# A decoder stack whose first gated layer opens with one plain pair, with token sums from copies and output scales by a root

## The edit

Layer M's blocks become 2|4|4|4 tiles instead of 4|3|3|4, so that two more tiles go by seven products. ScalarE keeps a float32 copy of the transposed tokens (`x_half`) from the banks; VectorE makes the four token sums from these copies with one subtraction each per half, instead of from the hi and lo parts. The order of the opening is changed on ScalarE, VectorE and GpSimd, and the split of the attention's weights (`mix_rest`) moves behind M's second block. The output's scales come from a square root on ScalarE, a reciprocal and one step of refinement, in place of an integer guess and two steps.

```diff
-    blocks = [Block("M", 0, 4, False), Block("M", 4, 3, False), Block("M", 7, 3, False), Block("M", 10, 4, True),
+    blocks = [Block("M", 0, 2, False), Block("M", 2, 4, False), Block("M", 6, 4, False), Block("M", 10, 4, True),
...
+OPENING = {"M": 2, "F": 4}
...
@@ gpsimd
-                    if p == 0 and b.pending is not None and b.pending.layer == "SSD":
-                        mix_rest()
-                    if p == 1:
-                        prepare(b.layer, 4)
-                        prepare(b.layer, 5)
+                    if p == b.straight // 2 - 1:
+                        if p == 0:
+                            wait(pool, "xn_done", b.norm0)
+                        prepare(b.layer, b.straight)
                         for i in range(2):
                             split_lo(b, i)
...
+                        if b.layer == "M" and b.first == OPENING["M"]:
+                            mix_rest()
...
+                    if b.opening:
+                        rest_of(b.layer, b.straight)
                     for i in range(2, 4) if b.opening else ():
                         split_lo(b, i)
                     if b.opening:
-                        rest_of(b.layer, 4)
-                        rest_of(b.layer, 5)
-                        prepare(b.layer, 6)
+                        prepare(b.layer, b.straight + 1)
+                        rest_of(b.layer, b.straight + 1)
+                        prepare(b.layer, b.straight + 2)
@@ scalar
+            def keep(j, tile, bk):
+
+                act.wait_ge(S["xT_lo_done"], j + 1)
+                copy(x_half[tile // 4][:, :, tok(tile % 4)], bank[bk][:, :].rearrange("p (k n) -> p k n", k=KD), "x_kept")
...
+            def root(i):
+
+                n = (len(OUT_GROUPS[i - 1]) if i else 0) + (len(OUT_GROUPS[i]) if i < len(OUT_GROUPS) else 0)
+                act.wait_ge(S["dve_scale"], ROW_SCALES + i + 1)
+                act.activation(rt[:, 0:n], ve[:, 0:n], ACT.Sqrt, scale=-1.0).then_inc(S["act_scale"], 1)
...
                 if b.opening:
+                    sum_hi(b, 1)
+                    sum_hi(b, 2)
                     for i in range(2, 4):
                         split_hi(b, i)
                     sum_hi(b, 4)
+                    hi_up(b.layer, b.straight + 1)
+                    hi_sums(b.layer, b.straight + 1)
+                    sum_hi(b, 3)
                 if b.moe:
+                    act.preload_act_table(ACT.Sqrt)
@@ vector
+            def finish_root(m, i, shifted):
+
+                y, v, w = ry[:, 0:m], ve[:, 0:m], rt[:, 0:m]
+                dve.wait_ge(S["act_scale"], ROW_SCALES + i + 1)
+                link(dve.reciprocal(y, w))
+                link(dve.tensor_tensor(w, y, y, ALU.mult))
+                link(dve.tensor_tensor(w, w, v, ALU.mult))
+                link(dve.scalar_tensor_tensor(out=y, in0=w, scalar=3.0, in1=y, op0=ALU.add, op1=ALU.mult))
...
+            def x_sums(b, half):
+
+                wait(dve, "x_kept", b.norm0 - (0 if half else NT // 2))
+                even, odd = (x_half[half][:, :, :].rearrange("p k (q e n) -> p k e q n", q=2, e=2)[:, :, e] for e in range(2))
+                one, two, three, four = (quarters(x[:, :, :])[:, :, 2 * half:2 * half + 2, :] for x in part)
+                done = 2 * (b.layer == "F") + half + 1
+                dve.tensor_tensor(one, odd[:, 0:2], even[:, 0:2], ALU.subtract).then_inc(S["xs_sum1"], 1)
+                dve.wait_ge(S["xs_sum1"], done)
+                dve.tensor_tensor(two, odd[:, 2:4], one, ALU.subtract).then_inc(S["xs_sum2"], 1)
+                dve.tensor_tensor(three, odd[:, 2:4], odd[:, 0:2], ALU.subtract)
+                dve.wait_ge(S["xs_sum2"], done)
+                dve.tensor_tensor(four, even[:, 2:4], two, ALU.subtract).then_inc(S["xs_sum4"], 1)
...
+                last = p == b.straight // 2 - 1
+                if last and p:
+                    for half in range(2):
+                        x_sums(b, half)
                 product(b, g, 0, 2 * p, 0)
                 if pending is not None:
                     evac_pending(pending)
+                if last and not p:
+                    x_sums(b, 0)
                 product(b, g + 1, 1, 2 * p + 1, 0)
+                lo_down(b, p)
+                if last and not p:
+                    x_sums(b, 1)
+                product(b, g + 2, 0, 2 * p, 1)
+                product(b, g + 3, 1, 2 * p + 1, 1)
+                if last:
                     x_rest(b, 1)
                     x_rest(b, 2)
...
                         down_mid(b, tile, tile % 2)
-                        if tile == 0:
-                            x_fourth(b)
+                        if tile == 1:
+                            x_rest(b, 4)
                         if tile == 3:
-                            x_rest(b, 4)
+                            x_rest(b, 3)
@@ tensor
                 pe.wait_ge(S["xn_done"], j + 1)
                 wait(pe, "xT_lo_done", j - 1 if evacuated is None else evacuated)
+                wait(pe, "x_kept", j - 1 if evacuated is None else evacuated)
```

More of the change, by code:

```diff
@@ L52 @@
 BATCH = 4
+ROW_SCALES = T // P // BATCH
 MASKED = -1e30
@@ L186, in sevens @@
 def sevens(layer, tile):
-    return layer in "MF" and tile >= 4
+    return layer in "MF" and tile >= OPENING[layer]
 def seven_use(layer, tile):
     slot = tile % 2
-    return tile // 2 - 2 if layer == "M" else 5 + tile // 2 - 2
+    return tile // 2 - 1 if layer == "M" else 6 + tile // 2 - 2
 def build_program(nc, t):
@@ L319, in build_program @@
     wd_lo, e_t = place("wd_lo", [MAXT, D], F32R, at=e)
-    xs_hi, xs_lo, part, rest = ([None] * 3 for _ in range(4))
+    xs_hi, xs_lo, part = ([None] * 3 for _ in range(3))
     e = e_t
@@ L324, in build_program @@
         xs_lo[i], e = place(f"xs_lo{i}", [2, HALF], F32R, at=e)
-        rest[i], _ = place(f"rest{i}", [2, HALF], at=e)
+    x_half = [place("x_half0", [KD, HALF], at=mix_at + KD * D * 4)[0], place("x_half1", [KD, HALF], at=e)[0]]
+    for i in range(3):
         xs_hi[i], e = place(f"xs_hi{i}", [2, HALF], F32R, at=e)
-    part4, _ = place("part4", [KD, T], at=xT_lo_at)
-    rest4, _ = place("rest4", [KD, T], at=xT_hi_at)
+    part.append(place("part3", [2, HALF], at=e - 2 * HALF * 4)[0])
     up_odd = [None, None]
@@ L360, in build_program @@
     bank = [nc.alloc_psum_tensor(f"bank{i}", [P, 512], F32) for i in range(8)]
-    names = """small_in ln1_in xT_in0 xT_in1 xT_in2 xT_in3 x1_hi x1_lo r1_done diag_done r1_mm r1_row x_in0 x_in1 x_in2 x_in3 lat_in wv_in gains_in
+    names = """small_in ln1_in xT_in0 xT_in1 xT_in2 xT_in3 x1_hi x1_lo dve_scale diag_done r1_mm act_scale x_in0 x_in1 x_in2 x_in3 lat_in wv_in gains_in
         raw_in0 raw_in1 raw_in2 raw_in3 w_hi0 w_hi1 w_hi2 w_hi3 w_lo0 w_lo1 w_lo2 w_lo3 wp_first wp_added0 wp_added1 wv_hi wv_lo wps_hi wps_lo
         consts pads small_split dve_step pool_step
-        xn_done tr_mm xT_hi_done xT_lo_done
+        xn_done tr_mm xT_hi_done xT_lo_done x_kept
         ex_hi ex_lo e2_mm e2_hi e2_lo xl_mm xl_hi xl_lo p1_mm p1_done conv_tap conv_done conv_silu dtT_mm dtT_done dt_mm dt_v dt_exp
@@ L370, in build_program @@
         aged_done state_done o_mm
-        sums0 sums1 ux_hi0 ux_hi1 ux_lo0 ux_lo1 pool_sum xs_sum1 xs_sum2 xs_sum3 xs_sum4 xs_hi_done1 xs_hi_done2 xs_hi_done3 xs_hi_done4
+        sums0 sums1 ux_hi0 ux_hi1 ux_lo0 ux_lo1 pool_sum xs_sum1 xs_sum2 xs_sum4 xs_hi_done1 xs_hi_done2 xs_hi_done3 xs_hi_done4
         xs_lo_done1 xs_lo_done2 xs_lo_done3 xs_lo_done4
@@ L789, in diagonal @@
             def diagonal(half):
-                act.wait_ge(S["r1_done"], half + 1)
+                act.wait_ge(S["dve_scale"], half + 1)
                 for i in range(BATCH):
@@ L799, in row @@
                 act.wait_ge(S["r1_mm"], half + 1)
-                copy(r_row[:, half, :], bank[4 + half][:, :], "r1_row")
+                copy(r_row[:, half, :], bank[4 + half][:, :], "act_scale")
             act.wait_ge(S["ln1_in"], 16)
@@ L968, in _ @@
                 y_top(c)
+                if c >= 4:
+                    keep(c - 4, c - 4, 7)
             def activate(b, g, par):
@@ L1025, in sum_hi @@
             def sum_hi(b, i):
-                wait(act, f"xs_sum{i}", 1 + (b.layer == "F"))
+                wait(act, "xs_sum4", 2 * (1 + (b.layer == "F")))
                 if i == 4:
-                    copy(halves(xT_hi, 0, 1), halves(part4, 0, 1), "xs_hi_done4")
-                else:
+                    wait(act, "up_mm", b.group1)
+                    copy(halves(xT_hi, 0, 1), quarters(part[3][:, :, :]), "xs_hi_done4")
+                else:
+                    if i == 3:
+                        wait(act, "xs_lo_done4", 1 + (b.layer == "F"))
                     copy(xs_hi[i - 1][:, :, :], part[i - 1][:, :, :], f"xs_hi_done{i}")
@@ L1040, in pair @@
                         evac_hi(i, i, 6 + i % 2)
+                    for i in (NT - 4, NT - 3):
+                        keep(i, i, 6 + i % 2)
                 elif pending is not None:
```

(63 more changed lines are left out.)

## What the kernel has to compute

```python
h  = res + mamba2(rmsnorm(x, ln1_w), ...)            # SSD
x  = LN(x + h + silu(rms(h) @ gate.T) * (rms(h) @ up.T) @ down.T)   # "M", 1792 wide (14 tiles)
x  = LN(x + (silu(x @ W_gate.T) * (x @ W_up.T)) @ W_down.T)         # "F", 1376 wide (11 tiles)
x  = LN(x + attention(x))                            # "A", a sequence of one token per head
x  = LN(x + LN'(relu(x @ up)**2 @ down + routed(x))) # "E"
```

## Baseline

| | |
|---|---|
| median of three runs | 714.97 us (714.15 to 714.98) |
| profiled execution | 712.36 us, span 710.6 us |
| TensorE (PE) busy | 696.2 us, 98% |
| VectorE (DVE) busy | 437.2 us, 62% |
| ScalarE (ACT) busy | 313.8 us, 44% |
| GpSimd (POOL) busy | 333.4 us, 47% |
| chain that ended last | PE 89%, DVE 7%, issue 1%, DMA 1% |
| PE clock granted | 0.995 of full |

### One profiled run, no edit

How to read it: one execution, slowest core, us unless ns; L and a number is a source line. 1 busy time by engine, 2 the same in 40 slices (tenths; PEclk the granted TensorE clock), 3 DMA queues, 4 the chain that set the end, 5 groups by cost and what they waited for, 6 DMA issues and landing times.

```text
span 710.6 us, 8629 instructions
## 1 busy us (share of the span) xinstructions
PE 696.2 (98%) x3136; PEld 562.3 (79%) x3136; DVE 437.2 (62%) x796; ACT 313.8 (44%) x520; POOL 333.4 (47%) x271
## 2 busy tenths in 40 slices
PE   8999999999999999999999999999999999999993
PEld 6688877787888888888888878888888887888882
DVE  5789967995894533434465598343446765363666
ACT  4466676733333633425544243452544356532022
POOL 1110588854886574684540496567534104624000
PEclk9999999999999999999999999999999999999997
DMA  8998020000101111201200201120022101200012
GB/s 305 377 246 214 1 89 2 1 1 31 59 30 59 56 49 45 90 30 60 89 30 1 89 28 33 50 84 30 30 73 61 30 1 31 86 33 1 0 43 77
DMA packets 17177, 46.99 MB, mean 66 GB/s; under 512 B 2288, under 2 KB 2544, under 8 KB 16112
## 3 DMA queue, kind: packets, MB, share of 16 engines
q1 hardware_dynamic: 16272, 40.16, 16.8%
q0 software_dynamic: 864, 6.29, 4.3%
HBM read 44.35 MB, written 2.10 MB: 65 GB/s over the span
## 4 chain that ended last, share of the span: by engine, by line
PE 89%; DVE 7%; issue 1%; DMA 1%; ACT 0%; POOL 0%; SPq 0%; ACTq 0%; DVEq 0%
PE bank L1808 27%; PE bank L1810 27%; PE bank L1809 27%; PE bank L1830 2%; PE bank L1927 1%; DVE wd_lo L1563 1%; DVE rest L1592 1%; DMA x_f<-in_xT 1%; PE bank L1951 1%; PE bank L1959 1%; PE bank L1953 1%; DVE xs_lo L1622 1%; DVE hT L1554 1%; PE bank L1866 1%; PE bank L1859 1%
## 5 line engine op out<-in xcount | busy, mean ns | idle before, releaser
L1808 PE MATMUL bank<-xT_hi,up_hi 128*128 128x512 f32 x390 | 154.2, 395 | 1.5 <-DVE xT_lo L1303 1.3
L1810 PE MATMUL bank<-xT_hi,up_lo 128*128 128x512 f32 x390 | 152.2, 390 | 0.0
L1809 PE MATMUL bank<-xT_lo,up_hi 128*128 128x512 f32 x390 | 151.9, 390 | 0.0
L544 POOL TENSOR_TENSOR up_lo<-raw,up_hi 128x1024 fp32r<-128x1024 f32 (+1 forms) x35 | 76.4, 2188 | 134.3 <-ACT up_hi L743 129.8
L1808 PEld LDWEIGHTS bank<-xT_hi,up_hi 128*128 128x128 f32 x390 | 73.2, 188 | 19.6 <-DVE up_lo L1296 1.6
L1810 PEld LDWEIGHTS bank<-xT_hi,up_lo 128*128 128x128 f32 x390 | 73.2, 188 | 15.8
L1809 PEld LDWEIGHTS bank<-xT_lo,up_hi 128*128 128x128 f32 x390 | 73.2, 188 | 15.7 <-issue 0.5
L657 POOL TENSOR_TENSOR h_lo<-hT,h_hi 128x1024 fp32r<-128x1024 f32 (+3 forms) x38 | 67.6, 1805 | 26.0 <-ACT h_hi L743 26.0
L1808 PE MATMUL bank<-wd_hi,h_hi 128*128 128x512 f32 x200 | 78.4, 392 | 0.1
L1810 PE MATMUL bank<-wd_hi,h_lo 128*128 128x512 f32 x200 | 78.0, 390 | 0.0
L1809 PE MATMUL bank<-wd_lo,h_hi 128*128 128x512 f32 x200 | 78.0, 390 | 0.0
(11 more groups left out here) (257 smaller groups left out, 1504.1 us busy)
## 6 DMA issues: line engine op xcount, KB each, us to landing
raw<-in_up_M SPq DMA_DIRECT2D x14, 512.0 KB, 3.4
wps<-in_wp POOLq DMA_DIRECT2D x6, 1024.0 KB, 11.7
raw<-in_up_F SPq DMA_DIRECT2D x11, 512.0 KB, 3.3
raw<-in_down_M SPq DMA_DIRECT2D x6, 512.0 KB, 3.4
raw<-in_w_in SPq DMA_DIRECT2D x5, 512.0 KB, 7.7
raw<-in_down_F SPq DMA_DIRECT2D x5, 512.0 KB, 3.6
raw<-in_up_E SPq DMA_DIRECT2D x10, 256.0 KB, 2.7
x_f<-in_xT SPq DMA_DIRECT2D x4, 512.0 KB, 8.0
```

Of the source, the lines that this page charges most:

```text
L544: pool.tensor_tensor(dst, src, hi.bitcast(F32), ALU.subtract).then_inc(S[f"w_lo{slot}"], 1)
L1808: pe.matmul(out, s_hi, m_hi, start=first, stop=False, skip_group_check=onto)
L1809: pe.matmul(out, s_hi, m_lo, start=False, stop=False, skip_group_check=onto)
L1810: return pe.matmul(out, s_lo, m_hi, start=False, stop=last, skip_group_check=onto)
```

## Forecast, written ahead of the run

TensorE was taken to set the time where the change acts. Matmuls 2.8 us plus scale chains 0.9 us make 3.7 us saved, less some 0.2 for transposes waiting on copies: 711.4 us, range 709.8 to 713.0.

## On the chip

Run time stayed within half a per cent, up by 0.49%.

| | before | changed |
|---|---|---|
| median of 11 runs each, side by side | 713.57 us (711.65 to 714.98) | 716.80 us (715.52 to 718.32) |
| ratio | | 1.0049, 95% interval 1.0036 to 1.0062 |
| profiled execution, span | 712.36 us, 710.6 us | 717.20 us, 715.5 us |
| TensorE: busy, matmuls | 696.2 us, 3136 | 697.5 us, 3124 |
| VectorE, ScalarE, GpSimd busy | 437.2, 313.8, 333.4 us | 416.3, 330.1, 328.3 us |

The ratio is 3.5 us of 713.57 (2.6 to 4.4). The kernel has 12 matmuls fewer and VectorE 21 us less to do, and is slower.

A forecast was written before the change was run, and what follows sets the result against it.

The forecast's parts named there:

- would fit: M's opening: sums, splits and first seven-product weights fit within one pair and a shorter down stage; ScalarE and VectorE had room.
- The way to the other side that I named: Crowded opening: shared VectorE and GpSimd operations take two to three times as long; first seven-product tile waits some 6 us, about 717.5 us.
- The 12 matmuls: First layer: two tiles change from 48 to 42 matmuls each; at 0.23 us per matmul this saves 2.8 us.
- The scale chains at the end: After the last matmul: the root leaves four steps, 0.8 us, per chain, saving 0.5 and 0.4 us, together 0.9 us.
- One group of transposes: Transposes wait for the ScalarE copies, which costs some 0.2 us.
- put at 0: Gated layers: token sums from copies relieve VectorE and add eight ScalarE copies each; TensorE hardly waited there, counted 0.

## Afterwards

### Why the prediction was wrong

I had forecast 711.4 us (709.8 to 713.0), faster with a chance of 0.87 and slower with 0.05. The changed kernel took 716.80 us against 713.57 us for the kernel before it, a ratio of 1.0049 (1.0036 to 1.0062).

**The main cause is one wait in the wrong place of a queue.** In M's opening VectorE has the low part of the third token sum queued between the residual adds of token tiles 3 and 4. That low part needs ScalarE's high part, which on ScalarE stands behind the weights of the tile after the first seven-product one; and these need weight sums that GpSimd had only at 190.7 us. VectorE sat idle for 3.84 us with finished down products in front of it, the banks stayed full, and TensorE stood still for 4.68 us before the first seven-product tile. Moving that one ScalarE copy ahead of the weights, with nothing else changed (the same line serves F's opening, where the time stayed as it was), shrank the stop to 0.30 us and brought the time to 709.13 us, ratio 0.9947 (0.9929 to 0.9965) to the kernel before. The changed kernel's own ratio was 1.0049, so that 1% (7.3 us) lies between the two orders. In the two profiled executions 5.9 us of it fall between the end of the down stage and the end of M, which is the stop and the slower clock behind it; the rest lies in stretches of half-speed matmuls elsewhere (below).

**The step that failed: that the opening's extra work "would fit" within one pair and a shorter down stage, counted as 0.** It cost a stop of 4.68 us and 1.6 us of half-speed matmuls. I compared amounts of work with room on the engines in the first pair. For VectorE that room was used up: it was busy for 17.36 of the 18.00 us from 164, where the kernel before has 7.71. Yet the amount was not what cost: with the copy moved VectorE was just as busy at the same place (17.36 us, from 161.94, since that execution was 2.06 us earlier), and the stop was gone. In the 5.90 us in which TensorE stopped, VectorE worked for 3.83 us and ScalarE for 2.04. What I did not do was to follow each engine's new order to the first thing that it waits for, and ask what stands behind that thing in the queue. The order of three engines was in the diff; the chain VectorE (sum) <- ScalarE (high part) <- ScalarE (weights) <- GpSimd (weight sums) could be read from it, and so could the adds behind it that empty the banks.

The Trainium skill, on the page "PSUM — Partial Sum Buffer", section "Engine vs sequencer instructions", says that the queues of ScalarE, VectorE and GpSimd are strict FIFO. The trace agrees: the adds of tiles 4 to 7 ran at 195.20 us, right after the low part that began at 193.47 us, although most of their inputs were there by about 191 us.

**The way to the other side that I named had nearly the right time, by luck, and the wrong mechanism.** I named a wait of some 6 us before the first seven-product tile, giving 717.5 us, from operations that VectorE and GpSimd slow for each other. They do: a subtraction on VectorE took 0.68 us alone and up to 2.89 us beside GpSimd. But with the copy moved GpSimd's split took 3.58 us as against 3.56, the two low parts on VectorE 3.91 as against 3.92 us, and the stop was gone. And with the third sum left late but put behind all the adds on VectorE, the kernel took 710.42 us, ratio 0.9956 (0.9940 to 0.9973), with no stop at all. Crowding made the chain longer; in another order it costs next to nothing.

On the mutual slowing, the Trainium skill's page "SBUF — State Buffer", section "SBUF: two separate sides", states that VectorE operations with two SBUF inputs and GpSimd operations that read SBUF take turns on a shared port pair, each holding it for a whole instruction. The 0.68 and 2.89 us fit that.

**The stop also cost clock.** In the 3.70 us after it the granted clock was 0.57 and 10 matmuls ran, most of them 0.43 us apart instead of 0.23: the first eight steps took 197.22 to 200.66 = 3.44 us instead of 8 x 0.228 = 1.82, so 1.6 us more. I had no term for that. With the stop at 0.30 us the pace stayed at 0.23.

**The terms of the sum held.** The 12 matmuls went (3136 to 3124, at 0.228 us each 2.7 us). The scale chains at the end saved 1.1 us where I had 0.9. One group of transposes waited 0.2 us longer for the copies (1.07 instead of 0.87 us), as I had it. The stretch from the end of M to the end of F became 0.7 us shorter, which I had put at 0. My terms 2.8, 0.9 and -0.2 add up to 3.5 us; the forecast of 711.4 is 714.97 less 3.6. The kernel with the moved copy is 3.8 us below the kernel before (1.3 us either way). The two profiled executions add up; an offset is how much later the changed kernel is at the same place of the program:

| offset of the changed kernel, us | change | total |
|---|---|---|
| first matmuls of the SSD chunks (91.56 -> 92.84) | +1.28 | +1.28 |
| stop 4.68, slow clock 1.6, 12 matmuls -2.7; transposes that end M (370.53 -> 375.30) | +3.5 | +4.77 |
| transposes waiting for copies (386.89 -> 391.85) | +0.2 | +4.96 |
| F's opening (561.72 -> 566.02) | -0.7 | +4.30 |
| stage E, half-speed matmuls (699.31 -> 705.28) | +1.7 | +5.97 |
| chains after the last matmul (span 710.6 -> 715.5) | -1.1 | +4.9 |

**What stays open** is why the first and the fifth line are there: matmuls at half speed behind two stretches of very small ones, in code that the change does not touch (the last section). They vary from one execution to the next also in the kernel before; the mean granted clock of a run was 0.988 to 0.991 in the changed kernel, 0.990 to 0.995 in the kernel before, and 0.990 to 0.996 with the copy moved. These clocks tell how often they came. In the profiled executions the kernel with the moved copy had none (0.996), nor had the kernel before (0.995); the kernel with the third sum behind all adds had one (0.993); the changed kernel had two, beside the one behind the stop (0.988). Counted so, ten of 11 runs of the changed kernel had both, and of 16 runs of the kernel before six had none, eight one and two both. That is 1.25 more in a run, at about 1.6 us each 2.0 us (an estimate). Stop, clock, matmuls, copies, F and tail add up to another 2.0, so 4.0 us in all, beside a measured 3.5 (2.6 to 4.4). By this estimate the stop, less what the change saves, makes the kernel about 2.0 us slower, and these stretches make up the rest. Why the changed kernel had them in nearly every run was not explained.

### What to carry to other kernels

When a change reorders in-order engines, take every new wait in turn and list what is queued behind it: an operation that waits for a long chain must not stand ahead of one that frees a buffer the bottleneck wants next. Count a "fits in the slack" as 0 only after that list. Where a stop does show, one moved instruction tells order from amount: the work stays as it is and only the wait changes place.

### What the runs showed of the hardware

A stop of 4.68 us cost TensorE more than its length: the first matmuls after it ran at the lower level of its clock (granted 0.57 in that stretch; the levels are 1.2 and 2.4 GHz). Those after the stop of 0.30 us in the kernel with the moved copy did not. The same lower level came up with no stop, behind a stretch of very small matmuls. In the changed kernel this stretch is, in the chain that ended last:

```profile
47.33 1.87 PE bank L1906 x16
```

Busy time by stretches in the changed kernel (the stretch and its length, busy us and number of instructions of TensorE, its weight loads, VectorE, ScalarE and GpSimd, then the granted clock):

```profile
50.00:54.00 4.00, 4.00 (x12) 3.15 (x11) 3.86 (x7) 2.66 (x4) 0.85 (x1) 0.57 0.99 223
...
626.00:630.00 4.00, 4.00 (x13) 3.22 (x14) 1.83 (x9) 1.24 (x2) 2.08 (x2) 0.65 0.07 23
```

and in a kernel like the changed one, but with two plain pairs in M's opening as before (711.10 us):

```profile
50.00:54.00 4.00, 4.00 (x19) 3.27 (x19) 3.86 (x7) 2.67 (x3) 0.86 (x1) 1.00 1.06 239
...
620.00:624.00 4.00, 4.00 (x11) 3.17 (x12) 1.83 (x9) 1.06 (x1) 1.84 (x2) 0.57 0.02 6
```

The code up to 54 us is the same in both, and one ran 12 matmuls there and the other 19. TensorE was busy for all of the 4 us in each row, as the profile counts it, and 16 matmuls of 0.12 us each ran ahead of each place, also where the clock stayed at 1.00. So the small matmuls alone do not settle it; what does was not found. Such a stretch costs 1.6 to 1.7 us: in the two profiled executions the changed kernel goes from 0.30 us ahead of the kernel before at the first small matmuls (47.63 and 47.33) to 1.28 behind at 92.84, and from 4.31 behind at the second (620.02 and 624.33) to 5.97 at the last matmul's add. The Trainium skill's page "TensorE: Matmul & The Clock Gate", section "Part 1: The HAM clock gate", knows two levels and calls the warm-up variable from run to run; the traces agree in that the matmuls of these rows are 0.23 or 0.43 us apart, and that the same code ran at either level.
